# Attention scores over 32 rows per head, two heads side by side, and projections in high and low parts

**Trace summary.** One profiled execution on the slowest core, in us unless ns is written; L12 is line 12 of the kernel. 1 busy time (PEld: TensorE's weight loads), 2 busy tenths in 40 slices (PEclk: granted clock), 3 DMA queues, 4 the chain that ended last, 5 costly groups with the idle time before them and its releaser, 6 DMA issues.

```text
span 153.3 us, 3115 instructions; the slowest of 8 cores (150.4 to 153.3 us)
## 1 busy us (share of the span) xinstructions
PE 137.8 (90%) x1083; PEld 118.8 (78%) x1083; DVE 100.6 (66%) x345; ACT 84.0 (55%) x178; POOL 44.5 (29%) x76
## 2 busy tenths in 40 slices
PE   6949999789999999999995998899999998989971
PEld 4829998779699998999974897778686877677631
DVE  0397799966464777875665899768785949592121
ACT  3024695533633664226969364858665864647641
POOL 8433252503188912000476235020510113000000
PEclk9995999999999999999999569999999999999998
DMA  4999970000000000019118502011003000000002
GB/s 89 237 305 294 312 270 0 0 0 0 6 0 0 2 0 4 0 51 308 58 31 264 157 11 72 0 43 47 4 2 83 0 4 0 0 4 0 0 5 67
DMA packets 3395, 10.47 MB, mean 68 GB/s; under 512 B 650, under 2 KB 1276, under 8 KB 2996
## 3 DMA queue, kind: packets, MB, share of 16 engines
q1 hardware_dynamic: 3072, 10.17, 22.5%
q10 hardware_dynamic: 308, 0.10, 0.4%
HBM read 5.75 MB, written 0.26 MB: 39 GB/s over the span
## 4 chain that ended last, share of the span: by engine, by line
PE 62%; DVE 22%; issue 4%; DMA 4%; ACT 3%; POOL 2%; SPq 0%; DVEq 0%; ACTq 0%; POOLq 0%
PE banks L987 59%; DVE junk L934 5%; DMA x_tok<-x_dram 4%; DVE actT L854 2%; DVE qm L951 2%; PE banks L1180 2%; DVE kz L912 2%; DVE xst L731 1%; DVE x_tok L839 1%; DVE zs L796 1%; ACT experts L443 1%; DVE gt L784 1%; ACT hp L425 1%; DVE carry L798 1%; POOL ks L687 1%
## 5 line engine op out<-in xcount | busy, mean ns | idle before, releaser
L934 DVE CUSTOM_DVE_ANT_0 junk<-banks,mask 128x384 f32<-128x384 f32 x64 | 31.6, 553 | 2.0 <-PE banks L987 0.9
L515 ACT ACTIVATE sil<-banks,pack 128x384 f32<-128x384 f32 (+1 forms) x32 | 16.9, 528 | 25.3 <-PE banks L987 25.2
L987 PE MATMUL banks<-xh,W1s 128*128 128x384 f32 (+1 forms) x128 | 26.6, 331 | 1.5 <-DVE actT L854 1.4
L854 DVE SCALAR_TENSOR_TENSOR actT<-banks,pack,sil 128x384 f32<-128x384 f32 (+1 forms) x32 | 17.3, 549 | 9.0 <-ACT sil L515 8.5
L443 ACT ACTIVATE experts<-banks 128x512 f32<-128x512 f32 x32 | 18.1, 597 | 9.2 <-PE banks L987 9.0
L987 PEld LDWEIGHTS banks<-xh,W1s 128*128 128x128 f32 x128 | 20.5, 197 | 2.1 <-POOL W1s L593 1.6
L987 PE MATMUL banks<-experts,actT 128*128 128x128 f32 x160 | 20.5, 276 | 0.0
L987 PEld LDWEIGHTS banks<-experts,actT 128*128 128x128 f32 x160 | 19.6, 191 | 0.9 <-issue 0.2
L593 POOL TENSOR_TENSOR W1s<-experts,W1s 128x512 fp32r<-128x512 f32 x7 | 9.1, 1302 | 21.7 <-ACT W1s L398 21.7
L987 PE MATMUL banks<-xl,W1s 128*128 128x384 f32 (+1 forms) x64 | 15.2, 319 | 0.0
L839 DVE SCALAR_TENSOR_TENSOR x_tok<-banks,w,x_tok 128x128 f32<-128x128 f32 x40 | 11.9, 346 | 4.9 <-PE banks L987 4.6
(11 more groups left out here) (198 smaller groups left out, 241.1 us busy)
## 6 DMA issues: line engine op xcount, KB each, us to landing
experts<-experts_dram SPq DMA_DIRECT2D x8, 384.0 KB, 12.0
W1s<-kz SPq DMA_DIRECT2D x1, 1536.0 KB, 7.0
W1s<-W1s SPq DMA_DIRECT2D x1, 1536.0 KB, 7.1
pack<-pack_dram SPq DMA_DIRECT2D x1, 1028.0 KB, 15.3
W1s<-ks SPq DMA_DIRECT2D x8, 78.0 KB
pack<-pack_dram SPq DMA_DIRECT2D x1, 578.5 KB, 9.7
x_tok<-x_dram SPq DMA_DIRECT2D x1, 320.0 KB, 6.1
rcount<-rcount_dram SPq DMA_DIRECT2D x1, 320.0 KB, 12.2
```

The source lines that it names most:

```text
L515: S.activation(sil[:, u % 2, 0:n], bank[2 * (u % 2)][:, 0:n], ACT.Silu, bias=b1[:, j, e:e + 1]).then_inc(sil_ready, 1)
L854: V.scalar_tensor_tensor(out=actT[:, e % 2, j, 0:n], in0=bank[2 * (u % 2) + 1][:, 0:n], scalar=b1[:, 2 + j, e:e + 1], in1=sil[:, u % 2, 0: ...
L934: V.tensor_tensor_reduce(junk[:, 2 * (n % 2) + m, :].rearrange("p (k n) -> p k n", k=3), scores[:, :, m * P:(m + 1) * P], mask1[:, tile, : ...
L987: return pe.matmul(o, l, r_, start=first, stop=last, **k)
```

**Old kernel.**

| | us |
| --- | --- |
| median of 3 runs | 153.32 (153.18 to 154.56) |
| the profiled execution, its own time | 155.04 |
| its span, slowest core | 153.3 |
| TensorE matmul, busy | 137.8 (90%) |
| TensorE weight load, busy | 118.8 (78%) |
| VectorE, busy | 100.6 (66%) |
| ScalarE, busy | 84.0 (55%) |
| GpSimd, busy | 44.5 (29%) |
| chain that ended last | TensorE 62%, VectorE 22%, issue 4%, DMA 4% |

**Task.**

```python
xn = layernorm(x)
x = x + L0_attn(xn) + L0_ffn(xn)      # L0_attn: Q, K, and cumulative sums of low-rank (64) projections of K
                                      # and of z = cumsum(xn)/counts; L0_ffn: 8 experts, 2 of them per token
xn = layernorm(x)
x = x + L1_attn(xn) + L1_ffn(xn)      # L1_ffn: a fixed 128x128 map; L1_attn, below: 16 heads of size 8
# L1_attn: a query sees every fourth key of the whole sequence (256, causal) and the 64 keys of its own block
w = einsum('bhnqd,bhnkd->bhnqk', fq, concat(k_strided, k_block)) / sqrt(8) + mask
o = einsum('bhnqk,bhnkd->bhnqd', softmax(w), concat(v_strided, v_block))
```

**Patch.**

`kz` and its DMA copies, clearing and strided copies go. Score matmuls take the 32 rows of a head out of `ks` (one buffer for each group of heads) and `qs` or `qm`, and two heads in different rows follow each other into different banks. `km` holds the strided keys with the mark rows of either pair of tiles added (by GpSimd). The own and the other strided keys of a head come into one bank (step G, exponential of 512 columns), the local ones with their mask into another (steps B and L, exponential of 256 columns). A takes three banks in turn instead of two pairs, scores three instead of two. T goes into the second half of the bank of P. In layer 1 the low-rank projections take float32r operands in high and low parts, three products instead of one of float32; ScalarE makes the high parts and GpSimd the low ones.

```diff
-PARTS = ("local", "own", "other")
+PARTS = ("own", "other", "local")
-AB = ((0, 1), (2, 3))
-SB = (4, 5)
-END_SB = (1, 3, 4, 5)
+AB = (0, 1, 2)
+SB = (3, 4, 5)
...
-    for u in range(UNITS - 1):
+    for u in range(UNITS):
         more = u + 1 < UNITS
+        steps += [("G", u, 0)]
         steps += [("A", u + 1, 2)] * more
-        steps += [("S", u, 0)]
+        steps += [("G", u, 1)]
         steps += [("A", u + 1, 3)] * more
-        steps += [("S", u, 1)]
         if u:
             steps += [("P", u - 1, i) for i in range(len(PARTS))] + [("O", u - 1, 0)]
-        steps += [("S", u, 2)]
-        steps += [("N", u + 1, 0), ("M", u + 1, 0)] * more
-        steps += [("S", u, 3)]
+        steps += [("N", u + 1, 0)] * more
+        if u + 2 < UNITS:
+            steps += [("A", u + 2, 0)]
+        steps += [("B", u, 0), ("L", u, 0)]
+        steps += [("M", u + 1, 0)] * more
         steps += [("T", u - 1, 0)] * (u > 0)
-        steps += [("S", u, 4)]
+        steps += [("B", u, 1), ("L", u, 1)]
...
@@ scalar
+            def z_high(c):
+                act.wait_ge(z_ready, 2 * c + 1)
+                S.activation(zh[:, cols[c]], z[:, cols[c]], ACT.Copy).then_inc(zh_ready, 1)
...
+                    if c == 0 and e in (3, 4):
+                        z_high(e - 3)
...
@@ gpsimd
-            for e in range(3, E):
-                low(e)
+            low(3)
+            low(4)
+
+            pool.wait_ge(set2_sb, 1)
+            G_.tensor_tensor(Ll[:, 0:6 * R], L[:, :], Lh[:, 0:6 * R].bitcast(F32), ALU.subtract)
+            G_.tensor_tensor(Ll[:, 6 * R:7 * R], w["xt"], Lh[:, 6 * R:7 * R].bitcast(F32), ALU.subtract).then_inc(Ll_ready, 1)
...
+            z_low(0)
+            low(5)
+            low(6)
+            z_low(1)
+            low(7)
...
@@ vector, the piece of keys that it makes itself
-                    for r in range(GH):
-                        rows = slice(32 * r, 32 * r + KM)
-                        for dst, at in ((strided(lo, hi), every(lo, hi)), (slice(lo, hi), slice(0, n))):
-                            last = V.scalar_tensor_tensor(out=kz[0][rows, r, dst], in0=bank[wk.misc()][rows, at],
...
+                    for dst, at in ((slice(lo, hi), slice(0, n)), (strided(lo, hi), every(lo, hi))):
+                        last = V.scalar_tensor_tensor(out=ks[g][:, dst], in0=o[:, at], scalar=w1["bqk"][:, HG + g:HG + g + 1],
...
@@ tensor, step A
-                    mm(first[:, 0, :, :], q, k[:, two, TOK:KC], True, False, skip_group_check=True)
-                    mm(first[:, 1, :, :], q, k[:, two, OWN:TOK], False, True, skip_group_check=True)
-                    mm(second[:, 0, :, :], q, k[:, two, tiles[2 * p + i // 2]]).then_inc(a_ps, 1)
+                    for k, (keys, at) in enumerate(((slice(OWN, KC), slice(0, 2 * NG)), (tiles[tile], slice(2 * NG, KW)))):
+                        for m in range(2):
+                            r = 2 * (i % 2) + m
+                            rows = slice(32 * r, 32 * r + 32)
+                            last = mm(bank[AB[(2 * n + m) % 3]][:, at], qs[rows, heads, tiles[tile]], ks[heads][rows, keys],
+                                      k == 0, k == 1, skip_group_check=True)
+                    last.then_inc(a_ps, 1)
...
@@ tensor, step S before; G, B and L after
-                        for m, r in enumerate(two):
-                            last = mm(o[:, pair(m)], k[:, r, keys], q, m == 0, True, skip_group_check=True)
...
+                    if kind == "B":
+                        for m in range(2):
+                            mm(two[m][:, 0:PW].rearrange("p (t k) -> p t k", t=2), identr[:, :],
+                               mloc_r[:, :].unsqueeze(1).broadcast_to([P, 2, P]), True, False, skip_group_check=True)
+                    else:
                         pe.wait_ge(qm_ready, g + 1)
+                        pe.wait_ge(km_ready, heads + 1)
+                        for k in (1, 0):
+                            for m in range(2):
+                                rows = slice(32 * (2 * i + m), 32 * (2 * i + m) + 32)
+                                last = mm(two[m][:, (1 - k) * PW:(2 - k) * PW], km[rows, heads, p, k * NG:(k + 1) * NG],
+                                          qm[rows, g % 2, :], k == 1, k == 0, skip_group_check=True)
...
+                elif kind == "L":
+                    f = SCORES[wk.step]
+                    for t in range(2):
+                        for m in range(2):
+                            rows = slice(32 * (2 * i + m), 32 * (2 * i + m) + 32)
+                            last = mm(bank[SB[(f + m) % 3]][:, tiles[t]], ks[heads][rows, tiles[2 * p + t]],
+                                      qm[rows, g % 2, tiles[t]], False, t == 1, skip_group_check=True)
...
@@ tensor, the low-rank projections
-                        mm(bank[6][:, 0:n], LQ[:, 0:2 * R], xc).then_inc(r_ps, 1)
-                        mm(bank[7][:, 0:n], LK[:, 0:2 * R], zc).then_inc(r_ps, 1)
+                        project(bank[6][:, 0:n], 0, *xc)
+                        pe.wait_ge(zl_ready, c + 1)
+                        project(bank[7][:, 0:n], 3 * R, *zc)
...
+            def project(o, at, high, low):
+                mm(o, Lh[:, at:at + 2 * R], high, True, False)
+                mm(o, Ll[:, at:at + 2 * R], high, False, False)
+                mm(o, Lh[:, at:at + 2 * R], low, False, True).then_inc(r_ps, 1)
```

More of the change, by code:

```diff
@@ L144, in fill_banks, with score_fills @@
     return [(b, order[:n].count(b)) for n, b in enumerate(order)]
[L147 to L152, removed]
+def score_fills():
+    return {step: 2 * k for k, step in enumerate(s for s in STEPS if s[0] in "GL")}
 FILLS = fill_banks()
+SCORES = score_fills()
 FILL_OF = {step: n for n, step in enumerate(s for s in ALL_STEPS if s[0] in MISC)}
@@ L249, in build @@
         hp = [hp01[:, u, :] for u in range(2)] + [W1s[:, 2 * KE + u, :] for u in range(2)]
[L250 to L254, removed]
+        qs, ks0, qm = sb("qs", [P, HG, OWN], F32R), sb("ks", [P, KC], F32R), sb("qm", [P, 2, PW], F32R)
+        W1f = W1s[:, :, :].rearrange("p e n -> p (e n)")
+        km = W1f[:, 0:HG * 2 * PW].rearrange("p (g k c) -> p g k c", g=HG, k=2)
+        ks = [ks0[:, :]] + [W1f[:, HG * 2 * PW + g * KC:HG * 2 * PW + (g + 1) * KC] for g in range(HG - 1)]
+        marks, om = sb("marks", [P, 2, PW]), sb("om", [P, 1])
         junk, mx = sb("junk", [P, GH, KW]), sb("mx", [P, 2, 2, GH])
@@ L299, in build @@
         hp_ready = sem("hp_ready")
-        qk_ready, k_rows, kz_clear = sem("qk_ready"), [sem(f"k_rows{g}") for g in range(HG)], sem("kz_clear")
-        k0_ready = sem("k0_ready")
+        qk_ready, km_ready, t_ps = sem("qk_ready"), sem("km_ready"), sem("t_ps")
+        k0_ready, om_ready = sem("k0_ready"), sem("om_ready")
         a_ps, a_used, n_hi, n_ready, qm_ready = sem("a_ps"), sem("a_used"), sem("n_hi"), sem("n_ready"), sem("qm_ready")
@@ L325, in converted, with last_keys @@
             if piece == DVE_PIECE:
-                return k0_ready, GH
+                return k0_ready, 1
             return qk_ready, piece + (piece < DVE_PIECE)
+        def last_keys(g):
+            return max(PIECE[g, m] for m, v in enumerate(PIECES[g]) if v[0] == "K")
         def values_of(tile, h):
@@ L437, in layer1 @@
                     last.then_inc(m_used[wk.misc()], 1)
[L438 to L444, removed]
+                elif kind in "GL":
+                    for m in range(2):
+                        f, r = SCORES[wk.step] + m, 2 * i + m
+                        act.wait_ge(s_ps, f + 1)
+                        if g >= 2:
+                            act.wait_ge(p_used, len(PARTS) * (g - 1))
+                        n, at = (2 * PW, 2 * r * PW) if kind == "G" else (PW, (2 * GH + r) * PW)
+                        S.activation(pT[:, g % 2, at:at + n], bank[SB[f % 3]][:, 0:n], ACT.Exp).then_inc(p_ready, 1)
                 elif kind == "O":
@@ L447, in layer1 @@
                     if g >= 2:
[L448 to L451, removed]
+                        act.wait_ge(t_used, g - 1)
+                    S.activation(onum[:, g % 2, :], bank[OB][:, 0:PW], ACT.Copy).then_inc(on_ready, 1)
                 elif kind == "U":
@@ L551, in _ @@
                         act.wait_ge(rank_ps, 1)
[L552 to L555, removed]
+                        for k in range(2):
+                            S.activation(marks[:, k, NG:2 * NG], bank[6][:, k * PW:k * PW + NG], ACT.Copy)
+                        S.activation(om[:, :], bank[6][:, NG:NG + 1], ACT.Copy).then_inc(om_ready, 1)
+                        act.wait_ge(om_ready, 1)
+                        S.activation(marks[:, :, 0:NG], ones[:, 0:2 * NG].rearrange("p (k n) -> p k n", k=2), ACT.Copy,
+                                     scale=om[:, :])
+                        S.activation(bvT[:, :], bank[7][:, 0:P], ACT.Copy).then_inc(rows_ready, 1)
                     if c == 1 and e == LN2_AT:
@@ L629, in clear @@
```

(119 more changed lines are left out.)

146 lines of the change are left out of this document (59 added, 87 removed).

**Forecast.** The prediction took TensorE to fill nearly all of each 7.2 us attention unit in the second layer. From 153.3 us it took 9 us for eight units and 2 us ahead of the first scores: about 142 us, range 137 to 149.

**Outcome.** New time over old: 1.162, so slower.

The changed kernel takes 178.87 us (median of 4 runs, 178.09 to 179.49) against 153.44 us for the kernel before in the same comparison: a ratio of 1.162, 95% interval 1.156 to 1.168. It is 25.4 us slower.

A forecast was written before the change was run, and what follows sets the result against it.

The forecast's parts named there:

- The step that failed: Second-layer attention: 16 + 6 score steps, 2.4 us instead of 3.5, take 1.1 us from a unit's TensorE time, to about 5.8.
- pairs of heads overlap: Attention scores: 32 of a unit's 38 steps lie in pairs on disjoint rows and overlap, 2.4 us instead of 3.5.
- The unit of 6.1 us: Second-layer attention: with waits among TensorE, VectorE and ScalarE a unit takes about 6.1 us, 1.1 us less, eight times, 9 us.
- The 2 us ahead of the first scores: Ahead of the first scores: four pairs of additions into the padded keys, 2.75 us together, become one pair, 2 us less.
- Nothing gained: Projections: three products for four passes, but added copies and subtractions on ScalarE and GpSimd in the expert stage; no gain counted.
- The strongest way to the other side: Attention: paired heads don't overlap, 38 steps for 32 add 0.66 us per unit, end at 157 us; slower by over 1%: 0.09.

**Why the prediction was wrong.**

The forecast was 142 us with a range of 137 to 149; the time is 178.87 us. The main cause is TensorE's clock. With the score matmuls on 32 rows, TensorE is granted about half speed in most of the attention, and on the slowest core a unit of four heads and 256 queries takes 9.1 to 11.1 us instead of 7.2. The trace of the changed kernel holds the same three units at both levels: 29.6 us on the slowest core at 0.56 to 0.61, 20.8 us at 1.00 on the core that ended first.

- **The step that failed: a unit's TensorE time, 6.9 us, was lowered by 1.1 us as if the clock were a constant.** The page before showed full speed in every unit, and the forecast took over durations measured at that level for work that is of another kind. The change doesn't only shorten work; it takes away what brought the clock back. What the runs showed in its place: with every score matmul on 128 rows, everything else in order and number as in the change, the clock is 1.00 from 91 to 97 us on (two cores: 106 or 107) and the time 162.0 us. Eight extra matmuls of 512 columns in a unit, on 128 rows, bring the clock to 1.00 from about 119 us on most cores, with two short dips; eight on 32 rows at the same places keep TensorE busy without a gap, at 0.50 to 0.57 in the late units, and the kernel takes 207.7 us instead of 190.4 to 190.8. Six on 128 rows, placed where TensorE waits, bring the clock to 1.00 after three of the units on the slowest core and the kernel from 178.9 to 167.1 and 168.7 us, though it does more. The Trainium skill, in "TensorE: Matmul & The Clock Gate", section "What's actually happening", says that a monitor sets the clock by how busy the engine has recently been. The two levels agree with the traces here (0.50 and 1.00); that it follows busyness agrees only in part, since 14.14 us of 14.14 busy, mostly on 32 rows, ran at 0.50. Whether it is the fewer rows, or short stops for loads that the busy time doesn't show, wasn't told apart.
- **That pairs of heads overlap was right.** Four loads that spanned 0.53 us span 0.30 us. "TensorE: Matmul & The Clock Gate" in the Trainium skill, section "The mechanism", says that loads and matmuls in different row groups overlap; the trace agrees with these numbers.
- **The unit of 6.1 us was too short for the full clock, too.** TensorE's part was not far off: 6.05 to 6.38 us busy at 1.00, where 5.8 had been reckoned. But the waits among the engines, put at 0.3 us, were larger. The three units at 1.00, with no work put in, took 6.63, 7.70 and 6.48 us, 6.9 on average. In the longest, TensorE waits 1.3 us for exponentials, because ScalarE converts a projection piece ahead of them. So these units gain about 0.3 us each even there, not 1.1. Between the first and the last qm addition (where VectorE puts a unit's maxima into its queries) there are seven units of 9.8 us on average on the slowest core (68.6 us); at 6.9 us they would take 20 us less, most of the loss of 25.4. That is an estimate: no core had the full clock in all its units.
- **What the forecast left out besides the clock.** A change from 128-row to 32-row matmuls costs about 0.2 us at full clock: the next load starts 0.43 us after a 512-column matmul instead of 0.23. The weight loads of a unit show three or four such changes; what a change back costs wasn't read. Nor is the clock the only price of the new order of steps: with 128-row scores in it, where no such change is left, the kernel still takes 162.0 us and not 153. On one core that was compared in both traces, the first qm addition comes 2.7 us later, the seven units take 51.2 us instead of 46.9, with the waits for exponentials in them, and the part behind the last takes 15.2 us instead of 14.1.
- **The 2 us ahead of the first scores.** They were to come from one pair of additions into the keys instead of four. By the medians of the eight cores the first maximum comes 2.7 us sooner (81.2 us against 83.8), but 1.8 us of that were there already at the layer norm before it. Most of the rest lies between the first score matmul and the first maximum (0.85 us instead of 1.32). The additions into the padded keys had hardly been in the way: the first scores started right behind other work of TensorE, on the slowest core at 84.03 us, when two of the four pairs had been done.
- **"Nothing gained" for the projections in high and low parts was near the truth.** On core 0 the first projection starts 2.3 us sooner (29.7 us against 32.0) and the last product with the layer norm 2.7 us sooner (56.5 against 59.2): half a us between them. The 2.3 us came ahead of them: 1.0 us was there early in the expert stage (14.5 us against 15.5), and about 1.1 us is a wait of TensorE for VectorE's activation, just ahead of 30.0 us, that is no longer there. GpSimd no longer spends 2.66 us clearing `kz` at the start, but before it then stood idle for 2.48 us until VectorE was ready, so the trace doesn't show that as the reason.
- **The strongest way to the other side was the wrong one.** I had named pairs that don't overlap, 157 us. The clock's row stood on the page before, with its dip to 0.5 at the entry of the attention and its recovery under 128-row matmuls, and I didn't ask what the new matmuls would do to that recovery.

**What to carry to other kernels.**

Before matmuls on all rows are replaced by matmuls on few rows, look at the row of the granted clock and ask what work raises it again after each dip: here two heads side by side made pairs of score matmuls overlap and lost the clock, and 7.2 us became 9 to 11 on the slowest core. Compare units at the same clock, on all cores: one core of the changed kernel already showed what a unit costs at either level. See whether some of the work on all rows can stay, or be put where the engine waits anyway: 48 useless matmuls on 128 rows made the changed kernel 10 to 12 us faster. Grouping steps of one form may help too, since a change from 128-row to 32-row matmuls cost about 0.2 us here; that was not tried by itself.

**What the runs showed of the hardware that was not expected.**

- TensorE's records can be full without the clock rising: 13.60 us busy of 13.64 at 0.57, 14.14 of 14.14 at 0.50, with most score work on 32 rows. The same columns on 128 rows, with less busy time (9.53 us of 10.00), ran at 1.00.
- The same instructions in the same execution ran at either clock: the same three units took 29.6 us on one core (0.56 to 0.61) and 20.8 us on another (1.00), where the full clock held for 23.5 us without extra work and fell again after it. What decides between the two isn't shown.
- A weight load on 32 rows doesn't start beside a 128-row matmul in flight: behind one of 512 columns it came 0.43 us after the load before, with 0.24 us idle, at full clock, while 128-row loads start 0.23 us apart there.
- How fast a kernel gets out of a dip changes its time by several us from core to core: with the extras in the waits, cores ended at 160.7 us (mean clock 0.942) to 166.8 us (0.907).
